# Attention: the adjacency is turned by VectorE in blocks of 32x32 and placed by stores in runs of 128 bytes

**Trace summary.** The page is one execution under the profiler, slowest core; times in us unless marked ns, Lnnn a source line. Parts: engine busy times, 40 slices in busy tenths (PEclk is TensorE's granted clock), DMA queues, the critical chain, the costliest instruction groups (busy, mean ns, idle before and its releaser), DMA issues. The chain is left out here.

```text
span 2149.8 us, 54387 instructions
## 1 busy us (share of the span) xinstructions
PE 1989.3 (93%) x19383; PEld 1692.0 (79%) x19383; DVE 1716.3 (80%) x2623; ACT 1541.5 (72%) x2097; POOL 572.9 (27%) x310
## 2 busy tenths in 40 slices
PE   7988874999999999999999999994898898999998
PEld 7977863888888888888888888883665667887887
DVE  6554454889888988988889888976877878888887
ACT  6333322888888888888888888885767776777776
POOL 1000002444454544545444454403101110000000
PEclk9999996999999999999999999997999999999999
DMA  9998966454454555455454454516678778999997
GB/s 308 287 286 278 278 214 176 133 145 132 133 144 135 136 140 135 135 142 136 133 146 131 134 144 134 138 44 215 222 251 263 241 255 295 363 365 369 368 367 256
DMA packets 357636, 446.50 MB, mean 208 GB/s; under 512 B 19664, under 2 KB 201936, under 8 KB 357584
## 3 DMA queue, kind: packets, MB, share of 16 engines
q1 hardware_dynamic: 336768, 423.69, 63.1%
q10 hardware_dynamic: 20816, 22.16, 3.9%
HBM read 361.89 MB, written 83.89 MB: 207 GB/s over the span
## 5 line engine op out<-in xcount | busy, mean ns | idle before, releaser
L822 DVE CUSTOM_DVE_ANT_0 at_probs<-at_scores,at_mask 128x1024 f32<-128x1024 f32 x512 | 618.8, 1219 | 66.2 <-PE at_scores L681 56.5
L636 POOL TENSOR_SCALAR at_mask<-at_a_in 128x1024 bf16<-128x1024 f32 x124 | 449.9, 3628 | 720.2 <-DMA at_a_in<-adj_in 473.6
L1183 DVE TENSOR_TENSOR ll_a_low<-ll_a_in,ll_a_high 128x1024 fp32r<-128x1024 f32 x384 | 472.0, 1266 | 93.9 <-ACT ll_a_high L1118 80.0
L696 PE MATMUL at_turned<-ident,at_probs 128*128 128x128 f32 x4096 | 518.8, 275 | 3.1 <-ACT at_probs L768 2.8
L696 PEld LDWEIGHTS at_turned<-ident,at_probs 128*128 128x128 f32 x4096 | 460.3, 141 | 65.1 <-issue 28.6
L768 ACT ACTIVATE at_probs<-at_probs,at_neg 128x2048 f32<-128x2048 f32 x256 | 509.3, 1995 | 0.0
L773 ACT ACTIVATE at_probs<-at_turned 128x1024 f32<-128x1024 f32 x384 | 394.3, 1027 | 140.6 <-PE at_turned L696 140.2
L1118 ACT ACTIVATE ll_a_high<-ll_a_in 128x1024 fp32r<-128x1024 f32 x384 | 395.9, 1055 | 91.6 <-PE ll_acc L1050 91.6
L681 PE MATMUL at_scores<-k_stack_sb,at_q_in 128*128 128x512 f32 x1024 | 363.8, 437 | 2.6 <-DVE at_top L822 2.6
L1048 PE MATMUL ll_acc<-ll_a_high,ll_h_high 128*128 128x512 f32 x768 | 317.3, 413 | 37.4 <-DVE ll_a_low L1183 23.0
L1049 PE MATMUL ll_acc<-ll_a_low,ll_h_high 128*128 128x512 f32 x768 | 303.1, 395 | 0.0
(11 more groups left out here) (172 smaller groups left out, 1482.2 us busy)
## 6 DMA issues: line engine op xcount, KB each, us to landing
ll_a_in<-adj_t SPq DMA_DIRECT2D x256, 512.0 KB, 5.0
l_a_in<-adj_in SPq DMA_DIRECT2D x64, 1024.0 KB, 12.6
at_a_in<-adj_in SPq DMA_DIRECT2D x128, 512.0 KB, 5.3
adj_t<-at_stage SPq DMA_DIRECT2D x128, 512.0 KB, 3.8
ll_a_in<-adj_in SPq DMA_DIRECT2D x128, 512.0 KB, 6.9
k_stack_sb<-k_parts ACTq DMA_DIRECT2D x32, 256.0 KB, 7.4
at_q_in<-q_parts SPq DMA_DIRECT2D x256, 32.0 KB, 3.8
l_x<-x_in SPq DMA_DIRECT2D x8, 256.0 KB, 9.1
```

Of the source, the lines that this page charges most:

```text
L636: pool.tensor_scalar(mask[:, k, c * SW:(c + 1) * SW], a_in[:, c * SW:(c + 1) * SW], 0.0, HIDE, ALU.is_equal, ALU.mult).then_inc(mask_ready, 1)
L696: last = pe.transpose(turned[p % 2][:, r * P:(r + 1) * P], probs[:, h, p * WIDE + r * P:p * WIDE + (r + 1) * P], m.ident[:])
L822: dve.tensor_tensor_reduce(out=probs[:, h, part], in0=scores[p % 2][:], in1=mask[:, k, part], scale=1.0, scalar=HIDE / 2, op0=ALU.add, op1 ...
L1183: dve.tensor_tensor(a_low[:, g % SPLITS], a_in[:, g % RING], a_high[:, g % SPLITS].bitcast(F32), ALU.subtract)\
```

**Timings so far.**

| | before |
|---|---|
| time, median of 3 | 2149.45 us (2149.21 to 2150.45) |
| profiled execution: time | 2151.55 us |
| profiled execution: span | 2149.8 us |
| TensorE busy in the span | 1989.3 us (93%) |
| VectorE busy | 1716.3 us (80%) |
| ScalarE busy | 1541.5 us (72%) |
| GpSimd busy | 572.9 us (27%) |
| DMA | 446.50 MB in 357636 packets, mean 208 GB/s |
| granted TensorE clock, mean | 0.981 |
| stores to `adj_t` | 128 of 512 KB, first at 354.7 us, last at 1420.5 us |

**Computes.**

```python
h = jnp.maximum(_layernorm(x), 0.0)
x = x + _L0_gnn_ref(h, adj)                    # adj.T @ h, by column degree
h = jnp.maximum(_layernorm(x), 0.0)
x = x + _L1_gnn_ref(h, adj, ...)               # attention, below
h = jnp.maximum(_layernorm(x), 0.0)
x = x + _L2_gnn_ref(h, adj, ...)               # GRU cell on adj @ h
h = jnp.maximum(_layernorm(x), 0.0)
x = x + _L3_gnn_ref(h, adj, ...)               # needs adj and adj.T

# attention
attn = jnp.einsum('nhc,mhc->hnm', q, k) / np.float32(np.sqrt(C))
neg = jnp.where((adj == 0.0)[None], -jnp.inf, attn)
m = jnp.max(neg, axis=-1, keepdims=True)
e = jnp.where(mask[None], 0.0, jnp.exp(neg - m))
alpha = e / jnp.sum(e, axis=-1, keepdims=True)
out = jnp.einsum('hnm,mhc->hnc', alpha, v)
```

**Change tried.** The transposes of `adj` by TensorE, the copy by VectorE (in the opening by ScalarE) and the semaphore `a_turned` go. VectorE transposes the 32x32 blocks of a 128x1024 piece of `a_in` into `stage` in one instruction, at the start of its unit. Each block is then right in itself and stands in the wrong place, so that the store, now four `dma_start`s of 32 partitions each, places it: every run in DRAM is 32 elements, 128 bytes. `turned` is used in turn by the parts of every unit, with the parity of the head; the value tile follows that parity. The last two of eight groups of value products wait for VectorE's copy, where before all eight did; the fourth part of the scores ahead comes behind the value products.

```diff
@@ -515,6 +515,8 @@
     GC = 4
     G = NB // GC
     PAIR = WIDE // P
+    SUB = 32
+    STORE = 16 * P // SUB
     BY_ACT, BY_DVE = (0, 1, 2), (3,)
     with ExitStack() as ctx:
         sb = lambda name, shape, dt=F32: ctx.enter_context(nc.sbuf_tensor("at_" + name, shape, dt))
...
-        stage = sb("stage", [P, 2, PAIR, P])
+        stage = sb("stage", [P, 2, SW])
...
-        value, added_tiles = turned[1][:, 0:P], turned[1][:, CW:CW + HEADS * HC]
+        pair_of = lambda h, p: turned[(h + p) % 2]
+        value_of = lambda h: turned[h % 2][:, 0:P]
+        added_tiles = turned[0][:, CW:CW + HEADS * HC]
...
-        at_rows = dram.adj_t.rearrange("(h j p) n -> h p j n", j=PAIR, p=P)
+        at_rows = dram.adj_t.rearrange("(h c a) (i r b) -> h r i a c b", h=HEADS, a=SUB, r=P // SUB, b=SUB)
         def wait_copied(engine, u, p):
@@ -567,7 +572,7 @@
             def load_a(i, h, first=False):
                 if not first:
-                    wait_apart(sp, m.passed, a_turned, HEADS * (i - 1) + h + 1)
+                    wait_apart(sp, m.passed, a_copied, HEADS * (i - 1) + h + 1)
                     if isinstance(i, int) and i == 1:
                         wait_apart(sp, m.passed, first_mask, h + 1)
                     else:
@@ -583,7 +588,9 @@
             def store_stage(i, h):
                 wait_apart(sp, m.passed, a_copied, HEADS * i + h + 1)
-                sp.dma_start(at_rows[h, :, :, bass.ts(i, P)], stage[:, h % 2]).then_inc(stage_stored[h % 2], 16)
+                for r in range(P // SUB):
+                    sp.dma_start(at(at_rows[h, r], i), stage[r * SUB:(r + 1) * SUB, h % 2, :].rearrange("a (c b) -> a c b", b=SUB))\
+                        .then_inc(stage_stored[h % 2], 16)
             def load_x(i, k, first=False):
                 if not first:
@@ -625,7 +632,7 @@
                 store_x(i, i % 2)
             for k in range(2):
                 sp.wait_ge(x_stored[k], 16 * (NB // 2))
-                sp.wait_ge(stage_stored[k], 16 * (NB * HEADS // 2))
+                sp.wait_ge(stage_stored[k], STORE * (NB * HEADS // 2))
         @block.gpsimd
         def _(pool):
@@ -682,28 +689,21 @@
                                      m.k_stack[:, h, p * WIDE + c * CW:p * WIDE + (c + 1) * CW], start=True, stop=True)
                 last.then_inc(scored, 1)
-            def turn_a(i, h, to):
-
-                pe.wait_ge(a_loaded[h], 16 * i + 16)
-                for r in range(PAIR):
-                    col = h * SW + r * P
-                    last = pe.transpose(to[:, r * P:(r + 1) * P], a_in[:, col:col + P], m.ident[:])
-                last.then_inc(a_turned, 1)
-
             def turn(u, h, p):
                 pe.wait_ge(exp_ready, 2 * u + p // 2 + 1)
                 for r in range(PAIR):
-                    last = pe.transpose(turned[p % 2][:, r * P:(r + 1) * P],
+                    last = pe.transpose(pair_of(h, p)[:, r * P:(r + 1) * P],
                                         probs[:, h, p * WIDE + r * P:p * WIDE + (r + 1) * P], m.ident[:])
                 last.then_inc(transposed, 1)
-            def values(h):
-
+            def values(u, h):
                 for g in range(G):
+                    if g == G - 2:
+                        wait_copied(pe, u, 3)
                     for r in range(GC):
                         part = slice((g * GC + r) * P, (g * GC + r + 1) * P)
-                        last = pe.matmul(value[r * HC:(r + 1) * HC, :], m.v[:, g * GC + r, h * HC:(h + 1) * HC],
+                        last = pe.matmul(value_of(h)[r * HC:(r + 1) * HC, :], m.v[:, g * GC + r, h * HC:(h + 1) * HC],
                                          probs[:, h, part], start=(g == 0), stop=(g == G - 1))
                 last.then_inc(tiled, 1)
@@ -718,37 +718,33 @@
                 u = i * HEADS + h
                 scored_ahead = not (last and h >= HEADS - LEAD)
-                for p in range(PARTS):
-                    if p == 0:
-                        if last and h > 0:
-                            wait_copied(pe, u - 1, 2)
-                        else:
-                            pe.wait_ge(a_copied, u + HEADS)
-                    elif p == 1:
-                        if not (first and h == 0):
-                            pe.wait_ge(tiles_out, u)
-                        if h == 1 and not first:
-                            pe.wait_ge(out_ready, i)
-                    else:
-                        wait_copied(pe, u, p - 2)
-                    turn(u, h, p)
-                    if scored_ahead and p != 2:
-                        score(u + LEAD, (h + LEAD) % HEADS, i + (h + LEAD) // HEADS, min(p, 2))
+
+                def ahead(p):
+                    if scored_ahead:
+                        score(u + LEAD, (h + LEAD) % HEADS, i + (h + LEAD) // HEADS, p)
+
+
+                turn(u, h, 0)
+                ahead(0)
+                if not (first and h == 0):
+                    pe.wait_ge(tiles_out, u)
+                if h == 1 and not first:
+                    pe.wait_ge(out_ready, i)
+                turn(u, h, 1)
+                wait_copied(pe, u, 0)
+                turn(u, h, 2)
+                ahead(1)
+                wait_copied(pe, u, 1)
+                turn(u, h, 3)
+                ahead(2)
                 wait_copied(pe, u, 2)
-                if not last:
-                    turn_a(i + 1, h, turned[0])
-                if scored_ahead:
-                    score(u + LEAD, (h + LEAD) % HEADS, i + (h + LEAD) // HEADS, 3)
-                wait_copied(pe, u, 3)
                 if h == 0 and not first:
                     add_tiles(i - 1)
-                values(h)
-
-            for c in range(NS):
-                if c >= 2:
-                    pe.wait_ge(a_copied, c - 1)
-                turn_a(0, c, turned[c % 2])
-                score(0, 0, 0, c, first=True)
+                values(u, h)
+                ahead(3)
+
+            for p in range(PARTS):
+                score(0, 0, 0, p, first=True)
             for p in range(PARTS):
                 score(1, 1, 0, p)
             for h in range(HEADS):
@@ -770,7 +766,7 @@
             def copy_out(u, h, p):
                 act.wait_ge(transposed, PARTS * u + p + 1)
-                act.activation(probs[:, h, p * WIDE:(p + 1) * WIDE], turned[p % 2][:], ACT.Copy).then_inc(act_copied, 1)
+                act.activation(probs[:, h, p * WIDE:(p + 1) * WIDE], pair_of(h, p)[:], ACT.Copy).then_inc(act_copied, 1)
             def exp_of_gate(i):
                 act.wait_ge(logit_ready, i + 1)
@@ -778,7 +774,7 @@
             def tiles_of(u, h):
                 act.wait_ge(tiled, u + 1)
-                act.activation(tiles[:, h, :], value, ACT.Copy).then_inc(tiles_out, 1)
+                act.activation(tiles[:, h, :], value_of(h), ACT.Copy).then_inc(tiles_out, 1)
             def unit(i, h, k, first=False, last=False):
                 u = i * HEADS + h
@@ -793,11 +789,6 @@
                     exp_of_gate(i - 1)
                 tiles_of(u, h)
-            for c in range(NS):
-                act.wait_ge(a_turned, c + 1)
-                if c >= 2:
-                    act.wait_ge(stage_stored[c % 2], 16)
-                act.activation(stage[:, c % 2], turned[c % 2][:].rearrange("p (j n) -> p j n", n=P), ACT.Copy).then_inc(a_copied, 1)
             for c in range(2):
                 exponentials(0, 0, 0, c)
             for i in range(2):
@@ -829,12 +820,15 @@
             def copy_out(u, h, p):
                 dve.wait_ge(transposed, PARTS * u + p + 1)
-                dve.tensor_copy(probs[:, h, p * WIDE:(p + 1) * WIDE], turned[p % 2][:]).then_inc(dve_copied, 1)
-
-            def copy_a(i, h):
-                dve.wait_ge(a_turned, HEADS * i + h + 1)
-                dve.wait_ge(stage_stored[h % 2], 16 * (2 * i + h // 2))
-                dve.tensor_copy(stage[:, h % 2], turned[0][:].rearrange("p (j n) -> p j n", n=P)).then_inc(a_copied, 1)
+                dve.tensor_copy(probs[:, h, p * WIDE:(p + 1) * WIDE], pair_of(h, p)[:]).then_inc(dve_copied, 1)
+
+            def turn_a(i, h):
+
+                stored = STORE * (2 * i + h // 2)
+                dve.wait_ge(a_loaded[h], 16 * i + 16)
+                if not (isinstance(stored, int) and stored == 0):
+                    dve.wait_ge(stage_stored[h % 2], stored)
+                dve.transpose(stage[:, h % 2, :], a_in[:, h * SW:(h + 1) * SW]).then_inc(a_copied, 1)
             def out_steps_of(i, k):
@@ -895,27 +889,39 @@
                 if not first:
                     sum_up, safe, invert, scale = out_steps_of(i - 1, 1 - k)
                     logit, bound, one_more, beta = gate_steps_of(i - 1, 1 - k)
+                def ahead(p):
+                    if not (last and after >= HEADS):
+                        mask_part(u + LEAD, after % HEADS, i + after // HEADS, (k + after // HEADS) % 2, p)
+
+                def small(n):
+                    if first:
+                        return
+                    if h == 0:
```

(36 more changed lines are left out.)

**Estimate beforehand.** It took three engines near 7.4 us, waiting for one another, to need 7.9 us a unit, with transfers at 7.8 just under; likeliest 8.05 us, 0.4 less over some 124 units, saves 50 us: 2100 us, range 2065 to 2225.

**Outcome.** New time over old: 0.9629, so faster.

The changed kernel takes 2070.22 us (median of 4, 2066.82 to 2072.8) against 2149.69 us for the kernel before beside it: ratio 0.9629, 95% interval 0.9612 to 0.9646, so 79.5 us less. The profiled execution took 2068.93 us with a span of 2067.2 us.

A forecast was written before the change was run, and what follows sets the result against it.

The forecast's parts named there:

- TensorE bounds the kernel: Attention, 600 to 1200 us: TensorE shows no idle time and sets the unit of 8.45 us.
- 1.05 us a unit leave TensorE: Attention unit: removing eight adjacency transposes takes 1.05 us from TensorE and leaves it 7.4 us.
- three engines that wait for one another: Attention unit: three engines near 7.4 us each, waiting for one another, were expected to need 7.9 us.
- The later wait hides a little of VectorE's copy: Value products in attention: their later wait hides a little of VectorE's copy; no size given.
- VectorE's pass: Attention unit: VectorE's pass over 128x1024 elements takes about 1.15 us, replacing a 1.22 us copy from PSUM.
- the 7.5 us of the forecast: Attention unit: VectorE would need about 7.5 us after the change, without its waits for turned adjacency.
- 24 ns a run, 7.8 us a unit: Adjacency stores: 128-byte runs cost 24 ns each; all transfers need 7.8 us a unit, just under the engines' time.
- strongest way to a slower kernel: Stores: 29 ns a run, transfers 9.2 us a unit, VectorE held up, about 2235 us; slower overall had chance 0.40.

**Why the prediction was right in its direction and short by 30 us.**

**The cause of the measured outcome** is that TensorE set the pace of attention and lost the eight adjacency transposes of each unit, and that the late wait (only the last 16 of 64 value products wait for VectorE's copy) with the new order (the fourth part of the scores behind the value products, VectorE's turn first in its unit) let the rest of its work close up. With eight transposes a unit put back on TensorE and all else left changed, the kernel took 2167.4 us instead of 2070.2: all of the gain is gone. Put in a table, with times from two sessions whose kernels before stood at 2149.7 and 2151.6 us:

| | old order, all value products wait for the last copy | new order, all wait | new order, only the last 16 of 64 wait |
|---|---|---|---|
| eight transposes a unit on TensorE | 2151.6 us | not run | 2167.4 us |
| none of them on TensorE | 2110.0 us | 2233.1 us | 2070.2 us |

In all but the first kernel VectorE turns the adjacency and the stores go out in short runs. New order and late wait together bring nothing while TensorE has the transposes (16 us slower) and 40 us once it has not: the transposes had filled the time in which VectorE copied the fourth part. The 16 us are in small part four more units: the kernel of 2167.4 us has the transposes in all 128, the first beside other work in 124. Order and late wait belong together: with no transposes on TensorE and all value products waiting, the new order is 123 us slower than the old. The late wait in the old order was not run, so its share by itself stays open.

**TensorE bounds the kernel: right.** Before the change it was busy all of the 600 us looked at. Eight transposes took 0.83 us of it in a timeline of the kernel before, and put back into the changed kernel they made its unit 0.76 us longer. By the change the unit fell from 8.48 to 7.84 us.

**"1.05 us a unit leave TensorE": too large.** That was the busy time of a group whose matmuls overlap the next group's: in the kernel before, the next group's weight loads start 0.83 us after those of the eight transposes. TensorE was left with 8.48 - 0.83 = 7.65 us, and not 7.4. The forecast lost nothing by it, because it took 7.9 us for three engines that wait for one another. That margin was judged, not worked out, and it covered this error too: that 7.84 us were measured is in part luck.

**"The later wait hides a little of VectorE's copy": the size was wrong.** In the new order it is no small help but what the gain hangs on. With all value products of the changed kernel waiting for the copy it took 2233.1 us, 163 us more, with holes of 1.32 us a unit ahead of them. With only the transposes moved to VectorE, in the old order, the kernel took 2110.0 us, half of the gain. The trace of the kernel before gave a hint. Its first value product's weights came at 902.28 us, and without the 0.83 us of transposes they could have come at 901.45, but VectorE's copy of the fourth part ran from 900.60 to 901.82: a hole of 0.4 us. In that kernel of 2110.0 us they waited 0.52 us a unit for it.

**VectorE's pass, "about 1.15 us": it takes 1.24 us,** a little more than the copy from PSUM that it replaces (1.22 us). The Trainium skill, Vector Engine (DVE) Microarchitecture Reference, section 3.8, has the 32x32 transpose sustain one element per cycle per lane; the trace agrees in that 1024 elements cost about what a copy of 1024 costs, 1241 against 1210 to 1224 ns. VectorE had room for it: 564.54 us busy in 600, 7.38 us a unit, near the 7.5 us of the forecast.

**The stores, "24 ns a run, 7.8 us a unit": the term that failed.** The prediction has no other reason for going from 7.9 to 8.05 us a unit, and over 124 units that is 19 of the 30 us. The rest is small: 7.84 instead of 7.9 us makes 7 us, and a unit of 8.48 instead of 8.45 us before the change makes 4. The 24 ns came from a line drawn through the mean times of 512 and 1064 bytes and prolonged to 128. The share of the queues was 73.7% in the changed kernel and 57.6% with the same stores in runs of 512 bytes. With 40 ns for a run of 512 bytes that makes about 15 ns for one of 128, an estimate, and all transfers took 0.737 x 7.84 = 5.8 us of a unit. Fourfold shorter runs left the time alone, 2070.2 and 2069.4 us. The prediction's strongest way to a slower kernel, a run of 29 ns at which the transfers outlast the unit and VectorE stands in front of its stage buffer, thus did not come. The Trainium skill, DMA: Bandwidth & Descriptors, section Specifications, puts the smallest transfer at line rate at 512 bytes. The traces agree below that, with 8.5 bytes per ns and engine at 128 bytes against 12.8 at 512, but not at it, as 4 KB reach some 23; the three figures are estimates from the shares. What mattered was not the rate but whether the sum stays under the unit.

**What to carry to other kernels.**

Work taken off the bounding engine pays only as far as it was not filling a wait: look at what the engine would do in its place, and give it something that does not need the late result, here 48 of 64 value products. Price such work by the time from its start to the start of the group behind it (0.83 us here), not by the overlapped busy time of its group (1.05 us). A store in short runs cost no time here, with the queues' sum at 73.7% of a unit: sum it up against the time of a unit, and if one term of the sum has a size that no row shows, let the range carry it rather than the forecast.

**What was not expected of the hardware.**

- A run of 128 bytes in a strided store cost about 15 ns of a DMA engine where one of 512 cost 40 ns, both estimated from the queues' shares, less than the straight line through longer runs gave (24 ns).
- One wait placed in front of 64 instead of 16 products cost 1.3 us a unit, as much as the 1.21 us copy it waits for and a little more: TensorE stood 87.1 us in 66 units in front of the products, and nothing later in the unit made up for it.
- The transpose of 32x32 blocks on VectorE, SBUF to SBUF, took 1241 ns for 128x1024 float32, 31 ns more than a copy of the same size from PSUM in the same kernel.
